# A graph aggregation with residual and layer norm: chunks of 1024 columns and groups of 1024 rows in place of 512 and 2048

### Which function is being tuned?

```python
keep = (u >= 0.1).astype(x.dtype)
x_drop = x * keep / (1.0 - 0.1)
y = x + jnp.matmul(adj, x_drop)                  # adj 8192 x 8192, x and u 8192 x 64, all float32
m = jnp.mean(y, axis=-1, keepdims=True)
v = jnp.var(y, axis=-1, keepdims=True)
out = (y - m) / jnp.sqrt(v + 1e-5)
```

### What does the change do?

A group has 1024 rows instead of 2048, and there are 8 instead of 4; a chunk has 1024 columns instead of 512, and there are 8 to a group instead of 16. A chunk stays 4 MB in two halves, each now of two loads of 1 MB with runs of 4096 bytes. A product has 256 moving columns instead of 512, and a chunk has 128 products instead of 64, with a weight load for each. The building of x_rep takes one step per chunk of group 0 instead of one per two. TensorE's loop over the groups is written out instead of being a loop of its program, and the aggregate of a group fits in one PSUM tensor.

```diff
-    G = 4
+    G = 8
     ROWS = N // G
     TILES = ROWS // P
     UNITS = TILES // E
-    KC = 512
+    KC = 1024
     C = N // KC
     BLOCKS = KC // (B * E)
     J = KC // B
     COLS = TILES * B
...
-    STEPS = C // 2
+    STEPS = C
     WS = W // STEPS
...
-    assert COLS == 512 and E * D == P and WS * E * D == 512 and SPAN == 2 * 512
+    assert COLS == 256 and E * D == P and WS * E * D == 512 and SPAN == 512
...
-        agg = spread[0:2]
+        agg = spread[0]
...
-                    nc.scalar.activation(dst, acc[q][:, :].rearrange("f (n r) -> f n r", r=B), COPY).then_inc(sums_copied, 1)
+                    nc.scalar.activation(dst, acc[q][:, 0:COLS].rearrange("f (n r) -> f n r", r=B), COPY).then_inc(sums_copied, 1)
...
             def add_residual(g):
-                dve.wait_ge(agg_ready, 2 * g + 2)
+                dve.wait_ge(agg_ready, g + 1)
                 if g > 0:
                     dve.wait_ge(out_stored, g * 16)
-                for b in range(2):
-                    nc.vector.scalar_tensor_tensor(out=h[:, b * 512:(b + 1) * 512], in0=agg[b][:, :], scalar=1.0 / (1.0 - P_DROP),
-                                                   in1=x_sb[:, g * SPAN + b * 512:g * SPAN + (b + 1) * 512], op0=ALU.mult,
-                                                   op1=ALU.add).then_inc(h_ready, 1)
+                nc.vector.scalar_tensor_tensor(out=h[:, :], in0=agg[:, :], scalar=1.0 / (1.0 - P_DROP),
+                                               in1=x_sb[:, g * SPAN:(g + 1) * SPAN], op0=ALU.mult,
+                                               op1=ALU.add).then_inc(h_ready, 1)
...
                 if first:
-                    pe.wait_ge(spread_copied, (c // 2 + 1) * Q)
+                    pe.wait_ge(spread_copied, (c + 1) * Q)
...
-                        last = nc.tensor.matmul(acc[r][half * D:(half + 1) * D, :],
+                        last = nc.tensor.matmul(acc[r][half * D:(half + 1) * D, 0:COLS],
                                                 x_rep[part, c * (W // C) + w, q, half * D:(half + 1) * D],
                                                 adj_t[part, c % 2, j * COLS:(j + 1) * COLS],
                                                 start=(c == 0 and j < 2), stop=(c == C - 1 and j >= J - 2))
...
             spread_step(0)
-            contract(0, 0, first=True)
-            for c in range(1, C):
-                if c % 2 == 1 and c // 2 + 1 < STEPS:
-                    spread_step(c // 2 + 1)
+            for c in range(C):
+                if c + 1 < STEPS:
+                    spread_step(c + 1)
                 contract(0, c, first=True)
             pe.wait_ge(const_ready, 3)
-            with pe.Fori(1, G) as g:
+            for g in range(1, G):
                 contract(g, 0)
-                pe.wait_ge(h_ready, 2 * g)
+                if g > 1:
+                    pe.wait_ge(h_ready, g - 1)
                 fold_halves(g - 1)
                 for c in range(1, C):
                     contract(g, c)
```

More of the change, by code:

```diff
@@ L149, in _ @@
             for g in range(1, G):
-                act.wait_ge(agg_ready, 2 * g)
+                act.wait_ge(agg_ready, g)
                 copy_sums(g)
@@ L210, in _ @@
                 turn_chunk(g, 3)
-                dve.wait_ge(h_ready, 2 * g + 2)
+                dve.wait_ge(h_ready, g)
                 row_stats()
@@ L220, in _ @@
             add_residual(G - 1)
-            dve.wait_ge(h_ready, 2 * G + 2)
+            dve.wait_ge(h_ready, G)
             row_stats()
@@ L271, in fold_halves @@
                 for n in range(TILES):
-                    bank, col = divmod(n * D, 512)
-                    last = nc.tensor.matmul(agg[bank][:, col:col + D], sums[:, n * P:(n + 1) * P], fold[:, :],
+                    last = nc.tensor.matmul(agg[:, n * D:(n + 1) * D], sums[:, n * P:(n + 1) * P], fold[:, :],
                                             start=True, stop=True)
-                    if col + D == 512:
-                        last.then_inc(agg_ready, 1)
+                last.then_inc(agg_ready, 1)
             spread_step(0)
-            contract(0, 0, first=True)
-            for c in range(1, C):
-                if c % 2 == 1 and c // 2 + 1 < STEPS:
-                    spread_step(c // 2 + 1)
+            for c in range(C):
+                if c + 1 < STEPS:
+                    spread_step(c + 1)
                 contract(0, c, first=True)
             pe.wait_ge(const_ready, 3)
-            with pe.Fori(1, G) as g:
+            for g in range(1, G):
                 contract(g, 0)
-                pe.wait_ge(h_ready, 2 * g)
+                if g > 1:
+                    pe.wait_ge(h_ready, g - 1)
                 fold_halves(g - 1)
@@ L313, in store @@
                                h[:, :].rearrange("p (w f) -> p w f", f=E * D)).then_inc(out_stored, 16)
-            pool.sem_inc(h_ready, 2)
             nc.gpsimd.memset(fold[:, :], 0.0).then_inc(const_step, 1)
```

### What does the profiler show before the change?

The page is one execution under the profiler, slowest core; times in us unless marked ns, Lnnn a source line. Parts: engine busy times, 40 slices in busy tenths (PEclk is TensorE's granted clock), DMA queues, the critical chain, the costliest instruction groups (busy, mean ns, idle before and its releaser), DMA issues.

```text
span 767.2 us, 17966 instructions
## 1 busy us (share of the span) xinstructions
PE 548.6 (72%) x8384; PEld 211.2 (28%) x8384; DVE 599.9 (78%) x402; ACT 26.1 (3%) x49; POOL 31.0 (4%) x30
## 2 busy tenths in 40 slices
PE   1097868877797677768769767766769876687761
PEld 0033323222242223223214222222224322233221
DVE  2658988788889988878868978877886987888833
ACT  0111110011100000000010000000010000000000
POOL 1000000000000400000000210000000030000002
PEclk9999898899999989898979989998968998999896
DMA  9999999999999999999999999999998999999900
GB/s 309 362 346 376 387 386 386 386 386 380 385 387 385 371 391 386 386 387 380 386 386 327 386 389 386 386 386 386 381 384 309 376 388 387 386 386 387 379 18 28
DMA packets 148240, 276.00 MB, mean 360 GB/s; under 512 B 8384, under 2 KB 16576, under 8 KB 148160
## 3 DMA queue, kind: packets, MB, share of 16 engines
q1 hardware_dynamic: 139264, 268.47, 95.6%
q10 hardware_dynamic: 8320, 4.19, 1.9%
q0 software_dynamic: 576, 2.10, 0.8%
HBM read 272.63 MB, written 2.10 MB: 358 GB/s over the span
## 4 chain that ended last, share of the span: by engine, by line
DMA 48%; DVE 29%; PE 10%; SPq 8%; issue 4%; POOL 1%; ACT 0%; ACTq 0%; DVEq 0%
DMA adj_in<-adj 46%; DVE adj_t L171 27%; PE acc L262 9%; SPq L117 8%; PE spread L273 1%; DMA x_rep<-u 1%; DVE stats L189 1%; POOL rstd L297 0%; ACT sums L144 0%; DVE mean_var L193 0%; DVE h L183 0%; DVE h L232 0%; DVE x_rep L158 0%; POOL out L312 0%; ACTq L58 0%
## 5 line engine op out<-in xcount | busy, mean ns | idle before, releaser
L171 DVE STREAM_TRANSPOSE adj_t<-adj_in 128x2048 f32<-128x2048 f32 x256 | 575.5, 2289 | 131.9 <-DMA adj_in<-adj 108.6
L262 PE MATMUL acc<-adj_t,x_rep 32*64 32x512 f32 x8192 | 524.4, 660 | 187.6 <-DVE adj_t L171 173.5
L262 PEld LDWEIGHTS acc<-adj_t,x_rep 32*64 32x64 f32 x8192 | 193.9, 147 | 515.9 <-issue 297.1
L297 POOL TENSOR_TENSOR rstd<-var_eps,neg_half 128x16 f32<-128x16 f32 x4 | 12.6, 3156 | 727.5 <-DVE var_eps L196 727.5
L144 ACT ACTIVATE sums<-acc 128x512 f32<-128x512 f32 x16 | 8.3, 602 | 560.4 <-PE acc L262 560.4
L136 ACT ACTIVATE x_rep<-spread 128x512 f32<-128x512 f32 x32 | 16.5, 602 | 125.8 <-PE spread L247 125.8
L247 PE MATMUL spread<-x_rep,sel 32*128 32x512 f32 x64 | 10.1, 701 | 13.6 <-DVE x_rep L158 13.6
L273 PE MATMUL spread<-fold,sums 128*128 128x64 f32 x128 | 15.1, 276 | 2.3 <-ACT sums L144 2.3
L183 DVE SCALAR_TENSOR_TENSOR h<-spread,x_sb 128x512 f32<-128x512 f32 x8 | 5.0, 668 | 15.0 <-PE spread L273 15.0
L273 PEld LDWEIGHTS spread<-fold,sums 128*128 128x128 f32 x128 | 14.6, 192 | 5.6 <-ACT sums L144 3.2
L158 DVE SCALAR_TENSOR_TENSOR x_rep<-x_rep,x_sb 128x1024 f32<-128x1024 f32 x4 | 4.8, 1193 | 12.4 <-DMA x_rep<-u 12.4
(11 more groups left out here) (9 smaller groups left out, 1.4 us busy)
## 6 DMA issues: line engine op xcount, KB each, us to landing
adj_in<-adj SPq DMA_DIRECT2D x512, 512.0 KB, 7.9
x_sb<-x ACTq DMA_DIRECT2D x4, 512.0 KB, 21.1
x_rep<-u ACTq DMA_DIRECT2D x4, 512.0 KB, 24.0
out<-h POOLq DMA_DIRECT2D x4, 512.0 KB, 7.2
```

The source lines that it names most:

```text
L171: last = nc.vector.transpose(dst[:, e], src[:, e])
L262: last = nc.tensor.matmul(acc[r][half * D:(half + 1) * D, :], x_rep[part, c * (W // C) + w, q, half * D:(half + 1) * D], adj_t[part, c % 2 ...
L297: nc.gpsimd.tensor_tensor(rstd[:, :], var_eps[:, :], neg_half[:, :], ALU.pow).then_inc(rstd_ready, 1)
```

### How fast was the old version?

| | before |
|---|---|
| time, median of 3 (lowest, highest) | 767.8 us (763.93, 771.24) |
| the profiled execution: time, span | 769.06 us, 767.2 us |
| TensorE, busy (share) | 548.6 us (72%) |
| VectorE, busy (share) | 599.9 us (78%) |
| of it the transposes of adj | 256 of 2289 ns, 575.5 us |
| ScalarE, GpSimd, busy | 26.1 us, 31.0 us |
| the chain that ended last | DMA 48%, VectorE 29%, TensorE 10%, SyncE's queue 8% |
| loads of adj | 512 of 512 KB, 7.9 us from issue to landing |
| TensorE's products in the contraction | 8192 records, mean 660 ns |
| their idle time | 187.6 us, of it 173.5 us for VectorE's transposes |

### What was predicted before the run?

Over most of the span the load of adj was taken to bound the kernel. 767.8 - 29 (longer runs) + 4 (instruction fetch) + 4 (stalls at lower clock) - 7 (tail) = 740 us, range 723 to 768.

### What happened to the run time?

Change in run time: +7.8%.

| | before | after |
|---|---|---|
| time, median of 4 (lowest, highest) | 768.0 us (763.9, 771.2) | 837.8 us (822.5, 846.0) |
| the profiled execution: time, span | 769.06, 767.2 us | 832.92, 831.1 us |
| TensorE busy, idle before the products for "issue" | 548.6, 14.0 us | 571.0, 203.7 us |
| VectorE's transposes: idle for the load of adj, for TensorE | 108.6, 23.2 us | 6.2, 193.9 us |

The ratio of after to before is 1.078 (95% interval 1.064 to 1.093), taken from the fast runs alone, without the changed kernel's two slow ones of 842.6 and 846.0 us; so it is slower by about 60 us by this ratio, and by 70 us by the medians.

A forecast was written before the change was run, and what follows sets the result against it.

The forecast's parts named there:

- the term of 4 us: Instruction fetch: twice as many TensorE instructions to fetch give back some 4 us of the load's gain.
- The longer runs: Load of adj: packets of 4096 bytes cost about 160 ns, 403 GB/s instead of 386, 29 us less.
- The rival named for slower: TensorE: weight loads not hidden behind 256 columns, beat 0.39 us, chunk 12.5 us, about 845 us; chance of slower 0.11.
- The tail: Kernel's end: half the rows shrink fold, root, residual, statistics and store, 7 us less; last contraction stays 8.90 us.

### Why was the prediction wrong?

Forecast were 740 us (723 to 768) with a chance of 0.11 for slower; measured were 837.8 us.

**The main cause.** Products of 256 columns need twice as many TensorE instructions for the same work, 32768 of them in the contraction, and TensorE could not get them in time. They arrive in blocks of 16.4 KB, which hold 128 product instructions with 128 weight loads (each float32 product of the kernel is two of each). Such a block held 7.1 us of work at full clock with 512 columns and holds 3.7 us with 256, but beside the full load of adj it came only about every 6 us (seven blocks in 40.75 us of the timeline). Two of them a chunk make about 12 us, where a chunk of data needs 10.9. TensorE's waits for "issue" rose from 14.0 to 203.7 us. VectorE's waits for TensorE rose from 23.2 to 193.9 us, and its waits for data fell from 108.6 to 6.2 us. Three runs show it: halving the columns of most products but not their number left 827.9 us; leaving out half of the products brought 731.5 us; cutting the load to a quarter with all instructions in place left 6.4 us of pauses and brought 632.1 us. The changed kernel's own end agrees: as the load ended, the pauses shrank from 2.51 us to 0.80, 0.31 and none.

**The step that failed.** The forecast did count the instructions: it said that fetching twice as many gives back some 4 us, as a charge on the load of adj and without a working. As a share of the DMA engines the fetch is indeed small, 1.0% after against 0.6% before. The cost was the time until a block came, in which TensorE stood still, and this wait the forecast had at nothing. With the rest of its sum as it was, the term of 4 us had to be about 100 (837.8 less the 740 of the sum, and the 4). The kernel before gave a hint: one block there was a chunk's work, 7.1 to 8.8 us, and this was never set beside the time that a fetch takes. But the page of that kernel had no row with that time, since all but 14.0 us of it was hidden.

**The longer runs: the direction right, the rate somewhat high.** Forecast were 160 ns a packet, 403 GB/s and 29 us less. (160 ns for 4096 bytes against 84 ns for 2048 is 5%, which would make 405 of the 386.) With half of the products left out, so that the loads set the pace, a packet's share was 158 ns (0.945 x 729.7 us x 16 / 69632), slices reached 407 to 410 GB/s against 386 to 389, and the middle (60 to 680 us) had 393 on average against 381 before. That kernel was 36.7 us faster than the kernel before, but 11.6 us of this lie in its end, from the start of the last contraction (30.0 us before, 729.7 - 711.33 there, where that contraction too has half of its products), so that about 25 us are left for the load. In the changed kernel itself the time could not show any of it: with runs of 2048 bytes put back alone, in loads of 512 KB, it took 831.5 us, with 190.0 us of pauses. The DMA engines' time for the load differed by 29 us all the same, 756.6 with the short runs and 727.2 with the long ones. Whether the length of the runs or the size of the loads made the load faster was not parted.

**The rival named for slower: right side, wrong mechanism.** It had the weight loads no longer hidden behind 256 columns, a chunk of 12.5 us and 845 us. Its time was close by chance. The weight loads are hidden: the last chunk, after the load had ended, ran its 256 records in 7.25 us, and with a quarter of the load a chunk took 7.17 us where the granted clock was 1.00. A beat of 0.39 us for eight records would have made 12.5.

**The tail: right but for its contraction.** Forecast were 7 us less, with the last contraction unchanged. From the end of the last contraction the kernel before needed 21.1 us and the changed one 13.6 (fold 3.80 to 2.39, root 3.84 to 2.04). The contraction was not unchanged: it fell from 8.90 to 7.25 us.

**The loop written out** was not the cause: as a loop again the kernel took 848.8 us, more than with it written out, and its blocks are fetched anew in each pass (141 against 129).

**Where a block's 6 us go.** The trace keeps each packet of the instruction queue with its start and duration. In the changed kernel a packet took 0.98 us on average, and 1.07 us with a quarter of the load: the transfer is not what the load of adj makes long. Of its 113 pauses of TensorE over 0.5 us, 103 ended 2.1 to 2.9 us after a packet had begun (median 2.4), and the next packet began 3.75 us (median) after the products had begun again: 6.15 us together. With half of the columns in most products the two were 2.4 and 3.8 us. With a quarter of the load, in a stretch where three blocks followed such a pause (products from 123.5, 127.5 and 131.8 us), the next packet began after 1.4, 1.8 and 1.1 us. And in the changed kernel, once the load had ended, the last packets began 3.5 to 3.9 us apart. So what the load makes long is the wait before a packet begins.

**What stays open** is what that wait consists of, whether the packet is asked for late or stands behind the load's packets. The length of these is not what matters, 2048 or 4096 bytes alike.

### What carries over to other kernels?

Before products are made smaller, divide the engine's work by its instructions: a block of 256 instructions must hold more work than the fetch of the next takes, which beside a full load stream was about 6 us here. With 128 product instructions and 128 weight loads in a block, 512 columns held that (7.1 us) and 256 did not (3.7 us). Where the profile shows stretches of equal counts with "issue" between them and nothing else that released them, compare that count with the packets of the instruction queue. What took the pauses away here was half as many instructions, or a quarter of the load beside them; less work in each instruction did not.

### What was not expected of the hardware?

- The fetch of 2.11 MB of instructions, 1.0% of the DMA engines' time, cost some 200 us of TensorE's time, while 268 MB of adj flowed beside it (346 GB/s in all from 30 to 800 us). At 124 GB/s over the span the same fetch cost 6.4 us.
- Half of the columns in most products made TensorE's busy time 102.6 us shorter and the kernel no faster than its own spread (827.9 us against 822.5 to 846.0). The granted clock was 0.74 on average there, against 0.91, and this cost no time that shows: in the changed kernel a block at a granted clock of 0.68 took 5.40 us instead of 3.71, and the pause behind it was 0.54 us instead of about 2.5.
- With half of the products left out the granted clock was lower too, 0.77, and the kernel ran at 731.5 us all the same, since TensorE waited 291.8 us for VectorE.
